# 65-row tails with the bias in the weights, and queries and keys copied two groups at a time

## What was changed

Rows of normalised tokens (`xh`, `x2`, `x3`) get two more columns, filled with ones once at the start, of which the transposes take one, so that every tail `xTb` has 65 rows, the last of ones. The tail weights of the second attention's queries and keys and of the router get a 65th row: the biases, and zeros for the router. The first attention's tail matmuls take a 65th row of weights as well. ScalarE's six biased ACTIVATEs become three plain copies of two groups each; the scale of the queries is multiplied into the weights once. The value projection takes the tail first, and the first attention's takes only 128 of 192 columns for the 128-row part, as the rest of that block of weights is zero.

```diff
+TAIL = DIM - P + 1
+DIM1 = DIM + 2
-        wq2b = sb("wq2b", [DIM - P, GROUPS, P])
+        wq2b = sb("wq2b", [TAIL, GROUPS, P])
-        wk2b = sb("wk2b", [DIM - P, GROUPS, P])
+        wk2b = sb("wk2b", [TAIL, GROUPS, P])
-        rw_b = sb("rw_b", [DIM - P, EXPERTS])
+        rw_b = sb("rw_b", [TAIL, EXPERTS])
-        x2 = sb("x2", [P, 2, DIM])
+        x2 = sb("x2", [P, 2, DIM1])
-        q2_full = sb("q2_full", [P, GROUPS, SEQ])
-        k2_full = sb("k2_full", [P, GROUPS, SEQ])
+        qk2 = sb("qk2", [P, 2 * GROUPS, SEQ])
+        q2_full, k2_full = qk2[:, 0:GROUPS, :], qk2[:, GROUPS:, :]
...
+                for dst, j in ((wq2b, 2), (wk2b, 3)):
+                    for g in range(GROUPS):
+                        load(dst[DIM - P:TAIL, g, :], W["bias"][:, j, g:g + 1].rearrange("p a -> a p"))
...
+            for t in (xh, x2, x3):
+                pool.memset(t[:], 1.0)
+            pool.memset(x3Tb[:], 1.0)
+            pool.memset(rw_b[:], 0.0)
...
-                for f, (lo, hi) in enumerate(((0, P), (P, DIM))):
+                for f, (lo, hi) in enumerate(((0, P), (P, DIM + 1))):
...
-                        mm = pe.matmul(o, w[0:DIM - P, g, :], xTb[0:DIM - P, :], start=True, stop=True)
+                        mm = pe.matmul(o, w[0:TAIL, g, :], xTb[:, :], start=True, stop=True)
...
-            def project_values(steps, t, xa, xb, wa, wb):
+            def project_values(steps, t, xa, xb, wa, wb, wide):
-                    pe.matmul(o, xa[:, s], wa[:, :], start=True, stop=False)
-                    mm = pe.matmul(o, xb[:, s], wb[:, :], start=False, stop=True)
+                    pe.matmul(o, xb[:, s], wb[:, :], start=True, stop=False)
+                    mm = pe.matmul(o[:, 0:wide], xa[:, s], wa[:, 0:wide], start=False, stop=True)
-                project_values(A1_PE, tA2, xTa, xTb, wv1a, wv1b)
+                project_values(A1_PE, tA2, xTa, xTb, wv1a, wv1b, P)
...
-                    mm = pe.matmul(o, wb[:, g, :], x2Tb[0:DIM - P, :], start=False, stop=True)
+                    mm = pe.matmul(o, wb[:, g, :], x2Tb[:, :], start=False, stop=True)
-                project_values(B1_PE, tB1, x2Ta, x2Tb, wv2a, wv2b)
+                project_values(B1_PE, tB1, x2Ta, x2Tb, wv2a, wv2b, DIM)
...
-                act.copy(b, t[0:DIM - P, SEQ:2 * SEQ]).then_inc(steps.sem, steps.step(names[1]))
+                act.copy(b, t[0:TAIL, SEQ:2 * SEQ]).then_inc(steps.sem, steps.step(names[1]))
...
             def b_operands(i, n):
                 act.wait_ge(B1_PE.sem, B1_PE.at(i, f"qk{n}"))
-                for m in (2 * n, 2 * n + 1):
-                    src = tB1[:, (m % 2) * SEQ:(m % 2 + 1) * SEQ]
-                    if m < GROUPS:
-                        act.activation(q2_full[:, m, :], src, ACT.Identity, bias=bias_q[:, m:m + 1], scale=SCALE)\
-                            .then_inc(B1_ACT.sem, B1_ACT.step(f"q{m}"))
-                    else:
-                        g = m - GROUPS
-                        act.activation(k2_full[:, g, :], src, ACT.Identity, bias=bias[:, 3, g:g + 1])\
-                            .then_inc(B1_ACT.sem, B1_ACT.step(f"k{g}"))
+                act.copy(qk2[:, 2 * n:2 * n + 2, :], tB1[:, 0:2 * SEQ].rearrange("p (a b) -> p a b", a=2))\
+                    .then_inc(B1_ACT.sem, B1_ACT.step(f"qk{n}"))
...
-            dve.tensor_scalar(bias_q[:, :], bias[:, 2, :], SCALE, None, ALU.mult).then_inc(set_up, 1)
+            for t in (wq2a, wq2b):
+                dve.tensor_scalar(t[:, :, :], t[:, :, :], SCALE, None, ALU.mult).then_inc(set_up, 1)
...
             def b_split_queries(i):
-                dve.wait_ge(B1_ACT.sem, B1_ACT.at(i, "q2"))
+                dve.wait_ge(B1_ACT.sem, B1_ACT.at(i, "qk1"))
             def b_split_keys(i):
-                dve.wait_ge(B1_ACT.sem, B1_ACT.at(i, "k2"))
+                dve.wait_ge(B1_ACT.sem, B1_ACT.at(i, "qk2"))
...
-                    dve.tensor_scalar(dst[:, c, :], src[:, c, :], rs[:, c:c + 1], sh[:, c:c + 1], ALU.mult, ALU.add)\
+                    dve.tensor_scalar(dst[:, c, 0:DIM], src[:, c, :], rs[:, c:c + 1], sh[:, c:c + 1], ALU.mult, ALU.add)\
```

More of the change, by code:

```diff
@@ L146, in phase1 @@
         bias = sb("bias", [P, 4, GROUPS])
-        bias_q = sb("bias_q", [P, GROUPS])
         wo = sb("wo", [P, GROUPS, DIM])
@@ L174, in phase1 @@
         shift = sb("shift", [P, 1])
-        xh = sb("xh", [P, 2, DIM])
+        xh = sb("xh", [P, 2, DIM1])
         xTa = sb("xTa", [P, SEQ])
-        xTb = sb("xTb", [DIM - P + 1, SEQ])
+        xTb = sb("xTb", [TAIL, SEQ])
         k_full = sb("k_full", [P, GROUPS, SEQ])
@@ L201, in phase1 @@
         shift2 = sb("shift2", [P, 2])
-        x2 = sb("x2", [P, 2, DIM])
+        x2 = sb("x2", [P, 2, DIM1])
         x2Ta = sb("x2Ta", [P, SEQ])
-        x2Tb = sb("x2Tb", [DIM - P + 1, SEQ])
-        q2_full = sb("q2_full", [P, GROUPS, SEQ])
-        k2_full = sb("k2_full", [P, GROUPS, SEQ])
+        x2Tb = sb("x2Tb", [TAIL, SEQ])
+        qk2 = sb("qk2", [P, 2 * GROUPS, SEQ])
+        q2_full, k2_full = qk2[:, 0:GROUPS, :], qk2[:, GROUPS:, :]
         q2_hi = sb("q2_hi", [P, GROUPS, SEQ], F32R)
@@ L225, in phase1 @@
         shift3 = sb("shift3", [P, 2])
-        x3 = sb("x3", [P, 2, DIM])
+        x3 = sb("x3", [P, 2, DIM1])
         x3Ta = sb("x3Ta", [P, SEQ])
-        x3Tb = sb("x3Tb", [DIM - P, SEQ])
+        x3Tb = sb("x3Tb", [TAIL, SEQ])
         lg = sb("lg", [P, 2, EXPERTS])
@@ L264, in phase1 @@
         B1_PE = Steps(sem("b1_pe"), "xT qk0 qk1 qk2 " + upto("s", 2, "v", 8, "c0", 12, "c1 c2"))
-        B1_ACT = Steps(sem("b1_act"), "xTa xTb q0 q1 q2 k0 k1 k2 " + upto("exp", 2, "v0 v1", 8, "ct0", 12, "ct1 ct2"))
+        B1_ACT = Steps(sem("b1_act"), "xTa xTb qk0 qk1 qk2 " + upto("exp", 2, "v0 v1", 8, "ct0", 12, "ct1 ct2"))
         B1_DVE = Steps(sem("b1_dve"), "q_hi q_lo k_hi k_st "
@@ L287, in phase1 @@
         A1_KQ = (tA1, tA2, tA1)
-        B1_T = [("xT", B1_ACT, "xTb"), ("qk0", B1_ACT, "q1"), ("qk1", B1_ACT, "k0"), ("qk2", B1_ACT, "k2"),
+        B1_T = [("xT", B1_ACT, "xTb"), ("qk0", B1_ACT, "qk0"), ("qk1", B1_ACT, "qk1"), ("qk2", B1_ACT, "qk2"),
                 ("v", B1_ACT, "v1"), ("c0", B1_ACT, "ct0"), ("c1", B1_ACT, "ct1"), ("c2", B1_ACT, "ct2")]
@@ L325, in _ @@
             for dst, name in ((ident, "ident"), (wm, "wm"), (wq1, "wq1"), (wk1, "wk1"),
-                              (wv1a, "wv1a"), (wv1b, "wv1b"), (wq2a, "wq2a"), (wq2b, "wq2b"), (wk2a, "wk2a"),
-                              (wk2b, "wk2b"), (wv2a, "wv2a"), (wv2b, "wv2b"), (bias, "bias"), (wo, "wo"),
-                              (rw_a, "rw_a"), (rw_b, "rw_b"),
+                              (wv1a, "wv1a"), (wv1b, "wv1b"), (wq2a, "wq2a"), (wk2a, "wk2a"),
+                              (wv2a, "wv2a"), (wv2b, "wv2b"), (bias, "bias"), (wo, "wo"),
+                              (rw_a, "rw_a"),
                               (neg_lo, "neg_lo"), (sel_f, "sel"), (iota_e, "iota_e"), (tri_f, "tri"),
@@ L331, in _ @@
                 load(dst[:], W[name][:])
+            for dst, name in ((wq2b, "wq2b"), (wk2b, "wk2b"), (rw_b, "rw_b")):
+                load(dst[0:DIM - P], W[name][:])
+            with nc.allow_non_contiguous_dma(reason="a column of biases becomes a row of the weights, once"):
+                for dst, j in ((wq2b, 2), (wk2b, 3)):
+                    for g in range(GROUPS):
+                        load(dst[DIM - P:TAIL, g, :], W["bias"][:, j, g:g + 1].rearrange("p a -> a p"))
             load(bo[:, :], W["bo"].to_broadcast([P, DIM]))
@@ L408, in _ @@
             pool.memset(mean_mat[:], 1.0 / (SEQ * DIM)).then_inc(zeroed, 1)
-            pool.wait_ge(set_up, 9)
+            pool.wait_ge(set_up, 8)
             for t in range(SPARE):
@@ L452, in b_scatter @@
                             out_offset=bass.IndirectOffsetOnAxis(ap=slot_u[0:n, 2 * k + c:2 * k + c + 1], axis=0),
-                            in_=x3[0:n, c, :], in_offset=None).then_inc(rows_out, 16)
+                            in_=x3[0:n, c, 0:DIM], in_offset=None).then_inc(rows_out, 16)
             def body(i, a1, a2, b1, b2):
@@ L469, in _ @@
                 pe.sem_inc(steps.sem, len(steps.names))
-            pe.wait_ge(set_up, 9)
+            pe.wait_ge(set_up, 8)
             def a_columns(i, n):
@@ L770, in _ @@
                 act.sem_inc(steps.sem, len(steps.names))
-            act.wait_ge(set_up, 9)
+            act.wait_ge(set_up, 8)
             def a_xt(i, n):
@@ L786, in a_normal @@
                 act.wait_ge(A1_DVE.sem, A1_DVE.at(i, "shift"))
-                act.activation(xh[:, :, :], tok[:, :, :], ACT.Identity, bias=shift[:, :], scale=rstd[:, :])\
+                act.activation(xh[:, :, 0:DIM], tok[:, :, :], ACT.Identity, bias=shift[:, :], scale=rstd[:, :])\
                     .then_inc(A1_ACT.sem, A1_ACT.step("xn"))
@@ L791, in columns @@
                 act.copy(a, t[:, 0:SEQ]).then_inc(steps.sem, steps.step(names[0]))
-                act.copy(b, t[0:DIM - P, SEQ:2 * SEQ]).then_inc(steps.sem, steps.step(names[1]))
```

(27 more changed lines are left out.)

## What the kernel has to compute

```python
def reference(x, ...):
    h = _L0_tok_ref(x, ...)                       # patches -> tokens, first attention
    h = h + _L0_attn_ref(_layernorm(h), ...)      # second attention
    h = h + _L0_ffn_ref(_layernorm(h), ...)       # router, experts
    return h

# first attention: each head projects its own 16 features of the normalised tokens
q = jnp.einsum('bshd,hed->bshe', xh, Wq) + bq[None, None]
k = jnp.einsum('bshd,hed->bshe', xh, Wk) + bk[None, None]
v = jnp.einsum('bshd,hed->bshe', xh, Wv) + bv[None, None]
# second attention: each head projects all 192 features
q = jnp.einsum('bsd,hde->bhse', x, Wq) + bq[None, :, None, :]
k = jnp.einsum('bsd,hde->bhse', x, Wk) + bk[None, :, None, :]
v = jnp.einsum('bsd,hde->bhse', x, Wv) + bv[None, :, None, :]
# router
logits = flat @ router_w.T
```

## Baseline

| | |
|---|---|
| median time | 4321.28 us |
| profiled execution: span, mean granted clock | 4321.1 us, 0.933 |
| TensorE matmul, busy | 3548.0 us (82%) |
| VectorE, busy | 2408.5 us (56%) |
| ScalarE, busy | 2020.3 us (47%) |
| GpSimd, busy | 985.4 us (23%) |
| one image in phase 1 (two neighbouring windows) | 45.45 us |

### Its profile

The page is one execution under the profiler, slowest core; times in us unless marked ns, Lnnn a source line. Parts: engine busy times, 40 slices in busy tenths (PEclk is TensorE's granted clock), DMA queues, the critical chain, the costliest instruction groups (busy, mean ns, idle before and its releaser), DMA issues. The chain is left out here.

```text
span 4321.1 us, 95640 instructions
## 1 busy us (share of the span) xinstructions
PE 3548.0 (82%) x24982; PEld 2581.3 (60%) x24983; DVE 2408.5 (56%) x7842; ACT 2020.3 (47%) x6847; POOL 985.4 (23%) x1282
## 2 busy tenths in 40 slices
PE   2999999999999999999999999998289999992000
PEld 2666666666666666666666666665177777771000
DVE  1566666666666666666666666665633333332222
ACT  0555655656656556556565565564233333330000
POOL 2011211211211212112112111121111111115877
PEclk8899999999999999999999999999599999996555
DMA  2111111111111111111111111111222222222333
GB/s 61 36 49 45 46 47 47 45 49 45 47 47 45 48 46 45 47 46 45 49 44 48 46 45 48 47 44 31 86 60 60 60 60 60 61 60 75 101 99 97
DMA packets 270913, 234.43 MB, mean 54 GB/s; under 512 B 84277, under 2 KB 244216, under 8 KB 270888
## 3 DMA queue, kind: packets, MB, share of 16 engines
q1 hardware_dynamic: 213784, 163.82, 14.6%
q0 software_dynamic: 43280, 60.61, 4.8%
q10 hardware_dynamic: 13824, 9.69, 0.7%
HBM read 105.60 MB, written 60.26 MB: 38 GB/s over the span
## 5 line engine op out<-in xcount | busy, mean ns | idle before, releaser
L874 ACT ACTIVATE PB<-ps,nmax 128x197 f32<-128x197 f32 (+1 forms) x1536 | 634.7, 420 | 244.5 <-DVE nmax L1119 236.6
L1119 DVE TENSOR_REDUCE nmax<-ps 128x2 f32<-128x394 f32 (+1 forms) x768 | 427.4, 563 | 284.4 <-PE ps L648 283.9
L1048 DVE TENSOR_REDUCE nmax<-ps 128x2 f32<-128x394 f32 (+1 forms) x768 | 397.5, 559 | 243.2 <-PE ps L558 238.9
L834 ACT ACTIVATE PA<-ps 128x394 f32<-128x394 f32 (+1 forms) x768 | 380.3, 496 | 190.4 <-PE ps L591 188.6
L589 PE MATMUL ps<-qm_hi,k_st 128*128 128x394 f32 (+1 forms) x768 | 318.1, 414 | 0.0
L416 POOL TENSOR_TENSOR rstd<-var_eps,neg_half 128x1 f32<-128x1 f32 x64 | 35.5, 555 | 1214.9 <-DVE junk L989 1214.9
L647 PE MATMUL ps<-q2m_hi,k_st 128*128 128x394 f32 (+1 forms) x768 | 302.1, 393 | 10.0 <-ACT PB L874 3.5
L874 ACT ACTIVATION_READ_ACCUMULATOR PB<-ps,nmax 128x1 f32 (+1 forms) x1536 | 306.1, 199 | 0.0
L587 PE MATMUL ps<-nmT,sel 128*128 128x197 bf16 (+1 forms) x1536 | 261.7, 252 | 49.2 <-DVE nmT L1061 26.6
L1711 POOL DMA_INDIRECT y<-ys,slot_u x256 | 282.1, 1102 | 72.8 <-issue 65.3
L450 POOL DMA_INDIRECT xs<-x,slot_u x256 | 280.9, 1097 | 77.2 <-issue 77.2
(11 more groups left out here) (256 smaller groups left out, 8484.0 us busy)
## 6 DMA issues: line engine op xcount, KB each, us to landing
X<-in_x SPq DMA_DIRECT2D x64, 381.0 KB
xt<-xs SPq DMA_DIRECT2D x204, 96.0 KB, 1.9
ys<-yt POOLq DMA_DIRECT2D x204, 96.0 KB, 1.9
qm_hi<-q_hi SPq DMA_DIRECT2D x256, 73.9 KB, 2.1
q2m_hi<-q_hi SPq DMA_DIRECT2D x256, 73.9 KB, 2.1
X<-in_x SPq DMA_DIRECT2D x64, 207.0 KB
k_msk<-k_hi SPq DMA_DIRECT2D x256, 36.9 KB, 2.1
qm_lo<-q_lo SPq DMA_DIRECT2D x256, 36.9 KB, 2.1
```

Source lines behind the costliest of these rows:

```text
L834: act.activation(PA[0:r, g % 2, c, 2 * (p % 2):2 * (p % 2) + 2, :], ps[0:r, c, 0:2 * SEQ].rearrange("p (a b) -> p a b", a=2), ACT.Exp, sca ...
L874: e = act.activation(PB[0:r, g % 2, c, h % 4, :], ps[0:r, 4 + c, a * SEQ:(a + 1) * SEQ], ACT.Exp, bias=nmax2[0:r, c, h:h + 1], accum_out=Z ...
L1048: dve.tensor_reduce(nmax[0:ROWS[c], c, 2 * p:2 * p + 2], ps[0:ROWS[c], c, 0:2 * SEQ].rearrange("p (a b) -> p a b", a=2), AX.X, ALU.max, ne ...
L1119: dve.tensor_reduce(nmax2[0:ROWS[c], c, 2 * p:2 * p + 2], ps[0:ROWS[c], 4 + c, 0:2 * SEQ].rearrange("p (a b) -> p a b", a=2), AX.X, ALU.ma ...
```

## A guess before measuring

The prediction took TensorE to be busy in nearly all of phase 1, with VectorE limiting what the rough-score stretch gives back. 4321 less 102 us (1.6 us times 64 images) plus 3 gave 4222 us, 4180 to 4262 in 8 of 10 cases.

## On the chip

Change in run time: -3.6%.

| | before | after |
|---|---|---|
| median time, us | 4320.86 | 4165.67 |
| range of the runs | 4319.18 to 4325.67 | 4163.71 to 4166.65 |
| distance between two images in phase 1 | 45.64 | 43.48 |
| span of the profiled execution, mean granted clock | 4321.1, 0.933 | 4164.6, 0.935 |

The ratio is 0.9641 (95% interval 0.9627 to 0.9654): 155 us less. Both medians are of four runs. The distance is taken from an operation that GpSimd does once an image; the 61 distances with a full pipeline lie within 0.1 us of each other in either kernel. The 45.45 us of the table and the prediction ahead is the length of two windows, which were a little shorter than an image.

What follows compares the result with a forecast made beforehand.

Steps and rivals of the forecast that it cites:

- a saving of 1.6 us an image: Phase 1: the part of TensorE's saving counted as reaching the period, 1.6 us, times 64 images 102 us.
- TensorE's work was to shrink by some 3.4 us an image: Phase 1: 2.4 us second attention's switches, 0.8 first's, about 0.2 router logits, at most 0.2 value columns.
- VectorE's waits of 0.30 and 0.79 us: Rough-score stretch: all VectorE has left to give, so 1.1 us of the projections' 2.4 us an image counts.
- Logits and values: Router logits and first value projection: 0.2 us an image counted in the sum for both.
- short ones: Router logits: four short switches, about 0.2 us an image by estimate.
- The first attention's projections: Four switches, 0.8 us: one hides behind a wait, the rest feeds ScalarE and VectorE; 0.3 us counted.
- Three wide copies in place of six operations: Query and key copies in phase 1: ScalarE's work gets shorter, counted inside the other terms, no size of its own.
- The fills and small loads at the start: Start of the kernel: new fills and small loads cost about 3 us by estimate.
- The rival by which it would have been slower: Phase 1: denser TensorE work lowers the granted clock 5%, adding about 150 us, 4370 us; slower given 0.03.

## Looking back

### Why the prediction was wrong

The kernel went from 4321 to 4166 us. The prediction had the right cause and direction and said 4222 us, with a range down to 4180 us: 99 us less, where 155 were measured. It multiplied a saving of 1.6 us an image by 64, and that saving is the term that was mis-sized: 2.17 us were measured. Of the 57 us that the sum lacked, about 37 are this term, 11 the filling and draining of the pipeline, and 11 phase 3, the experts, in which no line was changed; 2 us more than forecast were lost at the start.

**The main cause is the 65th row.** In the kernel before, a matmul over 64 rows followed or preceded one over 128 rows some 20 times an image. At the 12 changes in the second attention's projections and three of the four in the first's no weight load ran for 0.23 us, and the next one started only 0.07 us before the profile's modelled end of the running matmuls; where such changes follow each other, a group took 0.53 us in place of 0.33 us. The four in the router cost 0.36 us together. With 65 rows the load starts 0.33 us before that end and runs under the matmul before it.

Put alone into the kernel before, with zeros as its weights in the second attention and the router, the 65th row brought the distance between images from 45.64 to 43.69 us and the time to 4178.8 us: 142 of the 155 us, of which 12 lie in phase 3 and are not the row's (see the last section). Taken out of the changed kernel it cost 109 us and brought the gap back; there, wider copies on ScalarE, worth some 26 us at 64 rows, make up for a part. The cause is thus shown from both sides; that the bias sits in the weights is not needed for it.

The Trainium skill, page "TensorEngine Tiling (Array Packing)", section "Key Properties", says that changing the tiling mode drains TensorE; its section "Available Configurations" lists 64-row tiles beside 128-row ones. If a matmul over 64 rows takes the 64-row mode and one over 65 rows does not, that rule gives what the traces show: 0.23 us without a load at 64 rows and none at 65.

**TensorE's work was to shrink by some 3.4 us an image.** Measured 3.01 us (busy 43.35 to 40.34 us). Right in kind, a little too high, and the terms behind it add up to 3.6 us with the value projection's 0.2 us.

**In the rough-score stretch VectorE's waits of 0.30 and 0.79 us were to be all it can give: 1.1 us.** In this stretch TensorE alternates the second attention's projections with the first attention's rough scores, whose maxima VectorE takes. The mechanism held and the size did not: the stretch shrank by 1.35 us. After the change VectorE runs there from one operation into the next and TensorE waits 0.92 us for it; with 0.41 us of VectorE's work left out of the changed kernel the distance fell by 0.42 us. But the two printed waits were not all of VectorE's slack: the fourth pair of maxima also started 0.16 us late, after a pause of 0.07 us that the timeline does not print, and each wait also cost the overlap of some 0.08 us that operations have which follow each other directly. From the first maximum to the last operation ahead of the transposed maxima VectorE took 13.52 us before, of which it was busy for 12.10 us, and 12.18 us after. The length less the work, 1.42 us, comes closer to the measured 1.35 us than the printed waits, which gave 0.25 us too little. Windows of VectorE's part of the stretch, before and after (stretch, us, busy us of PE, PEld, DVE, ACT, POOL, granted clock, DMA share, GB/s):

```profile
1506.48:1520.00 13.52, 12.95 (x63) 8.42 (x61) 12.10 (x30) 3.78 (x11) 2.45 (x3) 1.00 0.24 56
```
```profile
1526.23:1538.41 12.18, 10.85 (x63) 8.89 (x61) 11.92 (x30) 3.03 (x8) 2.45 (x3) 1.00 0.27 61
```

**Logits and values were entered with 0.2 us.** This was the largest slip: 0.58 us were measured. The four logit matmul groups took 0.97 us before and 0.61 us after, so 0.36 us, where I had called the switches "short ones". Computing the first attention's value projection over all 192 columns again, in the changed kernel, took 0.22 us more an image. I had priced the two at 0.2 us each and then entered 0.2 us for both, as if something downstream would take the rest. Nothing did: none of TensorE's waits there grew.

**The first attention's projections were entered with 0.3 us.** From the first of them to the next image TensorE took 5.23 us before and 4.78 us after; less the 0.22 us of the value columns this is 0.23 us. The forecast was 0.07 us too high.

So the term for one image was 1.6 us and is 2.17 us (1.35 + 0.36 + 0.22 + 0.23, to 0.01 us). Over the 61 distances between images in which the pipeline is full this is 132 us, in place of the 102 us that were forecast for 64.

**Three wide copies in place of six operations were to shorten ScalarE's work, inside these terms.** ScalarE empties the projections of queries and keys, two groups at a time in the wide form and one in the other. In the changed kernel six plain copies in place of three wide ones made no difference (4166.3 against 4165.7 us), and with 65 rows and a value projection of 192 columns, six biased operations (43.69 us an image) were as good as three wide copies (43.70 us). At 64 rows the same copies alone saved 0.39 us an image and some 26 us in all (ratio 0.9940, 0.9923 to 0.9956). They shorten TensorE's wait for ScalarE; once VectorE sets the pace of the stretch, that only lengthens TensorE's wait for VectorE.

**What the sum left out.** I multiplied one period by 64 and stopped there. Filling and draining the pipeline of phase 1 gave 17.7 us, where three more images at 2.17 us would give 6.5 us. In the first turns of the loop, which are partly empty, the granted clock falls at times to the lower of its two levels (1.2 in place of 2.4 GHz). Windows over the first turns, before and after, and in each the part of the second distance at the lower level (the same columns):

```profile
65.40:250.00 184.60, 164.77 (x979) 116.19 (x980) 91.84 (x287) 80.53 (x268) 16.94 (x21) 0.87 0.15 39
126.50:150.40 23.90, 23.05 (x66) 14.93 (x65) 11.56 (x24) 4.58 (x13) 1.71 (x2) 0.50 0.21 45
```
```profile
70.20:245.00 174.80, 148.67 (x1015) 114.05 (x1015) 92.69 (x292) 81.56 (x271) 17.41 (x22) 0.93 0.16 42
135.20:138.60 3.40, 3.40 (x14) 2.90 (x13) 2.08 (x4) 0.54 (x2) 0.00 (x0) 0.50 0.44 95
```

The mean clock there rose from 0.87 to 0.93. The second distance alone shrank from 47.90 to 39.01 us, with 23.9 us at the lower level before and 3.4 us after. A full image saves 2.17 us, so by estimate the other 6.7 us go with the clock; why the clock fell for a shorter time was not tested, and the drain at the end was not taken apart. Another 11 us came in phase 3 (rows through the experts, tile by tile), where no line was changed (see the last section); the sum had nothing for it. The fills and small loads at the start cost 5.1 us, forecast as 3.

**The rival by which it would have been slower** was a lower clock in phase 1. It did not come: the granted clock is 1.00 in an image before and after.

### What to carry to other kernels

Where float32 matmuls over 128 rows alternate with tails of 64 rows (shorter tails and other types were not measured), read the weight loads in the timeline: if they stand clear of the matmul before them, make the tail one row longer, with zeros or with the bias, before anything else. Price what another engine can give back in a stretch by its end-to-end length less its work, not by the gaps that are printed, and enter each term once. A saving on an engine that is waited for counts only while no third engine sets the pace: the same copies were worth some 26 us before this change and nothing after it.

### What the hardware showed that was not expected

Phase 3 became 11 us faster without a changed line. Waits in 713 and 702 us of phase 3 (engine, line, waited for: us in total, times, longest), before and after:

```profile
PEld ps L1568 <- issue: 22.9, 95, 0.4
```
```profile
PEld ps L1571 <- issue: 0.6, 2, 0.4
```

It is the same line of the source. Before, the load ahead of every second tile's second projection came 0.24 us late, 95 times; after, twice. Over the whole of phase 3 it was late 100 times in the kernel before, 101 times in the one with the wide copies alone, and at most 11 times in each of the six others. Over the eight kernels phase 3 took one of two times: 771.5 us in the kernel before and in the one with the wide copies alone, 759.4 to 760.5 us in the six others, the one with 64 rows among them. So neither the rows in the contraction nor the copies set it; what does stays open. It is a part of the 155 us (11 us), and of the 142 us that the 65 rows brought alone (12 us).

A stationary operand of 64 columns did not behave like a contraction of 64 rows. The kernel before transposes tails of 64 columns between others of 128 with no such gap (four loads in 0.47 us from 1506.28 us on), while around the groups of 32-column tiles the load waits about 0.3 us (0.26 to 0.32 us where the timeline names no other engine).

VectorE is busy in nearly all of the rough-score stretch after the change, but not all of that is its own work. Timeline of the kernel after, GpSimd and VectorE:

```profile
1531.29 1.01 POOL L440 TENSOR_TENSOR h1b<-h,bo 128x384 f32<-128x384 f32 x1
1531.39 1.31 DVE L1101 TENSOR_SCALAR x<-h,rstd,shift 128x192 f32<-128x192 f32 x2
```

Of the two normalisations in the second row the first takes 1.02 us, the second 0.37 us. In each of 48 images of the steady part the long one ends 0.12 us after GpSimd's addition; before the change another operation of VectorE is held so and ends within 0.02 us of it. This is some 0.6 us an image in the stretch that VectorE limits. That GpSimd holds it back is read from the order of the ends; no run tests it.
